# Experts in 32 steps of two row tiles and 8 steps of one, instead of 39 of two

### What is the reference?

```
h = rms_weight * (x * rsqrt(mean(x*x) + 1e-6))
scores = softmax(h @ gate_w.T);  top_w, top_i = top_k(scores, 2);  top_w /= sum(top_w)
a = einsum('th,eih->eti', h, w1);  g = einsum('th,eih->eti', h, w3)
eo = einsum('eti,ehi->eth', silu(a) * g, w2)          # 8 experts, i = 896, h = 256
out = x + sum over the two chosen experts of weight * eo
```

### Which lines change?

- 40 steps in place of 39: 32 of two tiles (here "pairs") and 8 of one tile ("singles"); step n is a single where n % 5 == 2. The table is worked out in two halves, one for the pairs and one for the singles, and SP waits for the second half at step 2. So a routing needs floor(rows / 256) pairs for each expert and at most one or two single tiles more.
- A single step is made the other way round: the 128 rows are stationary and the weights move, in two chunks of 512 and 384 inner columns. The chunk's w1 and w3 parts fill two PSUM banks. Silu and product are made on the whole chunk (`whole`: one chunk in spare space of `slices_f`, one in `zeros`), the result is turned by transposes (`turn_chunk`: four, then three, through the unused output bank of the single step), and ACT and DVE split what was turned. POOL does none of this. Then `down` runs for one tile.
- The order around a single s: its first chunk, the turning of the next step's rows, two downs of step s-1, its second chunk, the last two downs of s-1, the turning of the first chunk. The second chunk is turned after slot 0 of step s+1, and all seven downs of s are run in its slots 1 and 2.
- The slabs: the first slab of s+1 is split on ACT at the end of step s-1 and on DVE in s, the second in s, the third on ACT in slot 0 and on DVE in slot 1 of step s+1. In s+1 the slabs of s+2 are split on ACT in slots 2, 4, 5 and on DVE in slots 3, 5, 6.
- The scatters: in s POOL issues the second tile of s-2; both tiles of s-1 come in slots 2 and 5 of s+1; the tile of s in slot 1 of s+2. Row numbers are kept four deep in place of three.

```diff
-STEPS = (2 * T + NE * (GR - 1)) // GR
+PAIRS, SINGLES, PERIOD, ALONE = 2 * T // GR, NE, 5, 2
+STEPS = PAIRS + SINGLES
+CHUNKS = ((0, 4), (4, 3))
...
+def alone(n):
+    return n % PERIOD == ALONE
...
-    targets = sb("targets", [P, 3, GT], U32)
+    targets = sb("targets", [P, 4, GT], U32)
...
+        def chunk(n, j):
+            k, q, (first, count) = n % 2, slots_until(n) + j, CHUNKS[j]
+            for c in range(2):
+                pe.wait_ge(u_made, bank_had[q][c] + 1)
+                if j == 0:
+                    pe.wait_ge(wlo_made, n * 3 + c + 1)
+                cut = lambda part, kt: part[k][:, c, kt * I + first * P:kt * I + (first + count) * P]
+                terms = [t for kt in range(KD)
+                         for t in split_products(x_hi[:, k, kt, 0:P], x_lo[:, k, kt, 0:P],
+                                                 cut(w_hi, kt), cut(w_lo, kt))]
+                for m, (left, right) in enumerate(terms):
+                    ins = pe.matmul(ps[:, slot_banks[q][c], 0:count * P], left, right,
+                                    start=m == 0, stop=m == len(terms) - 1)
+                ins.then_inc(up_mm, 1)
+
+        def turn_chunk(n, j):
+            pe.wait_ge(u_made, slots_until(n) + j + 1)
+            if j:
+                pe.wait_ge(utlo_made, chunks_until(n) + j)
+            else:
+                pe.wait_ge(eo_made, tiles_until(n - 1))
...
+        def pair(n):
+            behind = n > 0 and alone(n - 1)
+            pe.wait_ge(xlo_made, n * 2 + 2)
             for it in range(KI):
-                up(n, k, it)
-                q = n * KI + it - LAG
-                if q >= 0:
-                    down(q // KI, q // KI % 2, q % KI)
-                if it < KD and not last:
-                    turn_rows(i + k, n + 1, 1 - k, it)
+                up(n, it)
+                if behind and it == 0:
+                    turn_chunk(n - 1, 1)
+                if behind and it in (1, 2):
+                    first, count = CHUNKS[it - 1]
+                    for m in range(first, first + count):
+                        down(n - 1, m)
+                if it >= LAG:
+                    down(n, it - LAG)
+                elif n and not behind:
+                    down(n - 1, KI - LAG + it)
+                if it < KD and n < STEPS - 1:
+                    turn_rows(n + 1, it)
+
+        def single(n):
+            pe.wait_ge(xlo_made, n * 2 + 2)
+            chunk(n, 0)
+            for mt in range(KD):
+                turn_rows(n + 1, mt)
+            for it in (KI - LAG, KI - LAG + 1):
+                down(n - 1, it)
+            chunk(n, 1)
+            for it in range(KI - LAG + 2, KI):
+                down(n - 1, it)
+            turn_chunk(n, 0)
```

More of the change, by code:

```diff
@@ L129, in split_products, with tiles_of, tiles_until, slots_until @@
     return [(hi_l, hi_r), (hi_l, lo_r), (lo_l, hi_r)]
+def alone(n):
+    return n % PERIOD == ALONE
+def tiles_of(n):
+    return 1 if alone(n) else GT
+def tiles_until(n):
+    return sum(tiles_of(m) for m in range(n))
+def slots_until(n):
+    return sum(len(CHUNKS) if alone(m) else KI for m in range(n))
+def pair_slots_until(n):
+    return sum(0 if alone(m) else KI for m in range(n))
+def chunks_until(n):
+    return sum(len(CHUNKS) if alone(m) else 0 for m in range(n))
+def slot_tables():
+    banks, had, slot_of, last, at = [], [], [], {}, 0
+    for n in range(STEPS):
+        for j in range(len(CHUNKS) if alone(n) else KI):
+            mine = [(at + m) % UPS for m in range(2 if alone(n) else 1)]
+            at += len(mine)
+            q = len(banks)
+            had.append([last.get(b) for b in mine])
+            last.update({b: q for b in mine})
+            banks.append(mine)
+            if not alone(n):
+                slot_of.append(q)
+    return banks, had, slot_of
 def attention_phase(nc, ctx, A, scratch):
@@ L1755, in table_vector @@
[L1755 to L1780, removed]
@@ L1792, in sync @@
     def sync(sp):
[L1793 to L1799, removed]
+        for m in range(2):
+            sp.wait_ge(A["scattered"][m], 16 * 2 * QT * (B // 2))
+        sp.wait_ge(padded, 16 * (2 + NE * (B + 1)))
+        load_rows(sp, 0, slice(0, GR))
@@ L1872, in vector @@
-        over_steps(dve, body)
-    def gpsimd(pool):
[L1875 to L1879, removed]
+                        if not alone(n):
+                            lo_of_x(n + 1, mt)
+        def single(n):
+            side(n)
+            lo_of_w(n + 1, 0)
+            chunk_up(n, 0)
+            lo_of_w(n + 1, 1)
+            for mt in range(KD):
+                lo_of_x(n + 1, mt)
+            chunk_up(n, 1)
+            share_of(n)
+            lo_of_chunk(n, 0)
@@ new lines, in vector, with keep_rows @@
+        lo_of_x(0, 0)
+        lo_of_x(0, 1)
+        for n in range(STEPS):
+            if alone(n):
+                single(n)
+            else:
+                pair(n)
+    def gpsimd(pool):
+        def keep_rows(n):
+            k, g = n % 2, tiles_of(n)
+            pool.wait_ge(x_in[k], n // 2 * 16 + 16)
+            if n >= 4:
+                pool.wait_ge(added, 16 * tiles_until(n - 3))
+            pool.tensor_copy(targets[:, n % 4, 0:g], x_raw[:, k, 0:g, ROW]).then_inc(target_kept, 1)
@@ L1945, in put_out, with pair @@
             if n >= 2:
-                act.wait_ge(added, 16 * GT * (n - 1))
-            for t in range(GT):
+                act.wait_ge(added, 16 * tiles_until(n - 1))
+            for t in range(tiles_of(n)):
                 act.activation(eo[:, k, t], ps[:, OUT_BANK + GT * k + t, 0:D], ACT.Copy,
                                scale=shares[:, k, t:t + 1]).then_inc(eo_made, 1)
-        hi_of_x(0, 0, 0)
-        hi_of_x(0, 0, 1)
-        def body(i, k, last):
-            n = i * 2 + k
+        def pair(n):
+            last, behind = n == STEPS - 1, n > 0 and alone(n - 1)
@@ L1956, in body @@
             for it in range(KI):
[L1957 to L1962 removed]
+                silu_of(n, it)
                 if it:
[L1964 removed]
+                    hi_of_u(n, it - 1)
+                if behind and it == 0:
+                    hi_of_chunk(n - 1, 1)
+                    hi_of_w(n, 2)
@@ L1973, in body, with single @@
-            hi_of_u(n, k, KI - 1)
-        over_steps(act, body)
-        put_out(STEPS - 1, (STEPS - 1) % 2)
+                    hi_of_x(n + 1, it // 2)
+            if not last and alone(n + 1):
+                hi_of_w(n + 2, 0)
+            hi_of_u(n, KI - 1)
+        def single(n):
+            tanh_of(n)
+            chunk_silu(n, 0)
+            hi_of_w(n + 1, 1)
+            for mt in range(KD):
+                hi_of_x(n + 1, mt)
+            chunk_silu(n, 1)
+            hi_of_chunk(n, 0)
+            put_out(n - 1)
@@ L1978, in tensor, with turn_rows @@
+        hi_of_x(0, 0)
+        hi_of_x(0, 1)
+        for n in range(STEPS):
+            if alone(n):
+                single(n)
+            else:
+                pair(n)
+        put_out(STEPS - 1)
     def tensor(pe):
-        def turn_rows(i, n, k, mt):
+        def turn_rows(n, mt):
+            k = n % 2
             if mt == 0:
-                pe.wait_ge(x_in[k], i * 16 + 16)
+                pe.wait_ge(x_in[k], n // 2 * 16 + 16)
             if n:
                 pe.wait_ge(xlo_made, n * 2)
-            for t in range(GT):
+            for t in range(tiles_of(n)):
```

334 lines of the change are left out of this document (231 added, 103 removed).

### What did one profiled run look like?

The page is one execution under the profiler, slowest core; times in us unless marked ns, Lnnn a source line. Parts: engine busy times, 40 slices in busy tenths (PEclk is TensorE's granted clock), DMA queues, the critical chain, the costliest instruction groups (busy, mean ns, idle before and its releaser), DMA issues. The chain is left out here.

```text
span 1908.1 us, 36231 instructions
## 1 busy us (share of the span) xinstructions
PE 1771.7 (93%) x12262; PEld 1315.8 (69%) x12262; DVE 1387.2 (73%) x2779; ACT 1231.8 (65%) x2322; POOL 1198.0 (63%) x1116
## 2 busy tenths in 40 slices
PE   3999999999999999999988989829999999999995
PEld 2455555555555555555447888729999999999995
DVE  4888888887878878888736887756666666666662
ACT  2377767776767767677665545417777777777773
POOL 5457555675657755445357556547777777777774
PEclk8799999999999999999999999959999999999998
DMA  6745665646655456655417575646666666666661
GB/s 179 143 110 102 134 148 118 132 111 116 141 120 139 108 114 134 132 120 123 103 40 279 189 256 196 252 158 214 208 208 216 219 215 212 222 209 213 220 211 21
DMA packets 134092, 309.26 MB, mean 162 GB/s; under 512 B 16890, under 2 KB 56954, under 8 KB 133652
## 3 DMA queue, kind: packets, MB, share of 16 engines
q1 hardware_dynamic: 118164, 285.35, 53.2%
q0 software_dynamic: 14304, 18.72, 4.9%
q10 hardware_dynamic: 1440, 2.89, 0.4%
HBM read 196.50 MB, written 110.13 MB: 161 GB/s over the span
## 5 line engine op out<-in xcount | busy, mean ns | idle before, releaser
L776 DVE TENSOR_REDUCE nz<-ps 128x1 f32<-128x512 f32 x1024 | 650.2, 683 | 165.5 <-PE ps L962 163.6
L711 ACT ACTIVATE spare<-ps 128x512 f32<-128x512 f32 x1024 | 571.4, 601 | 259.2 <-PE ps L972 255.0
L1899 POOL TENSOR_TENSOR kq<-slices_f,kq 128x256 fp32r<-128x256 f32 x273 | 375.5, 1382 | 140.8 <-ACT kq L1932 140.8
L972 PEld LDWEIGHTS ps<-kq 52*128 52x128 f32 x1024 | 101.8, 184 | 281.9 <-ACT spare L711 194.2
L962 PE MATMUL ps<-kq 50*128 50x512 f32 x1024 | 262.5, 441 | 16.8 <-DMA kq<-parts_kept 10.3
L972 PE MATMUL ps<-kq 52*128 52x512 f32 x1024 | 268.4, 500 | 9.0 <-ACT spare L711 6.5
L984 PE MATMUL ps<-spare,vaug 128*32 128x512 f32 x2048 | 274.1, 607 | 0.0
L1858 DVE TENSOR_TENSOR slices_f<-ps_f,slices_f 128x256 f32<-128x256 f32 x273 | 115.0, 421 | 199.9 <-ACT slices_f L1961 199.0
L962 PEld LDWEIGHTS ps<-kq 50*128 50x128 f32 x1024 | 195.1, 309 | 36.3 <-issue 18.2
L2001 PE MATMUL ps_f<-kq 128*128 128x256 f32 x1064 | 214.8, 284 | 0.0
L1961 ACT ACTIVATE slices_f<-ps_f 128x256 f32<-128x256 f32 x273 | 104.3, 382 | 124.8 <-PE ps_f L2001 123.7
(11 more groups left out here) (224 smaller groups left out, 3829.7 us busy)
## 6 DMA issues: line engine op xcount, KB each, us to landing
we_raw<-in_experts_w SPq DMA_DIRECT2D x117, 896.0 KB, 4.8
kq<-parts_kept SPq DMA_DIRECT2D x384, 128.0 KB, 4.6
xs<-zeros SPq DMA_DIRECT2D x64, 518.0 KB
parts_kept<-parts SPq DMA_DIRECT2D x64, 512.0 KB, 4.1
x_raw<-xs SPq DMA_DIRECT2D x39, 259.0 KB, 2.8
maxima<-nsplit SPq DMA_DIRECT2D x64, 128.0 KB, 3.5
x<-sum_tok SPq DMA_DIRECT2D x16, 512.0 KB, 2.7
x_tok<-x SPq DMA_DIRECT2D x16, 512.0 KB, 4.0
```

Source lines behind the costliest of these rows:

```text
L711: act.activation(probs[:, e % 8], ps[:, score_bank(e, par)], ACT.Exp, scale=SCALE).then_inc(exp_made, 1)
L776: dve.tensor_reduce(nz[:, g % 2, place:place + 1], ps[:, max_bank(m, par)], AX.X, ALU.max, negate=True).then_inc(max_made, 1)
L972: pe.matmul(ps[:, score_bank(e, par)], kst[block, par, pair, kt * P:(kt + 1) * P], qst[block, par, pair, :], start=True, stop=True).then_i ...
L1899: pool.tensor_tensor(u_lo[:, it], u_f[:, q % UPS], u_hi[:, it].bitcast(F32), ALU.subtract).then_inc(ulo_made, 1)
```

### How fast was the old version?

| | us |
|---|---|
| median of 3 runs | 1913.6 (1913.52 to 1921.25) |
| the profiled execution | 1909.84 |
| its span, first to last instruction | 1908.1 |
| TensorE busy in it | 1771.7 (93%) |
| DVE, ACT, POOL busy | 1387.2, 1231.8, 1198.0 |
| expert phase: first transposes of rows to the end | 1281.4 to 1908.1 |

### What was expected?

PE was taken to bound the expert phase, busy 581.00 of 581.00 us. PE work of -41.0 and waits of +8.0 gave -33.0 us, so 1909.84 became 1876.8; with 3.8 for the median, 1880, range 1867 to 1898.

### Faster or slower?

Faster: a run takes 1.3% less time than it did.

The changed kernel takes 1891.2 us (median of four runs, 1885.91 to 1895.94) against 1914.1 (1913.52 to 1921.25): a ratio of 0.9866, 95% interval 0.9845 to 0.9886. Run again beside the kernel before, it took 1885.39 against 1914.06, ratio 0.9861 (0.9836 to 0.9887). I forecast 1880, between 1867 and 1898.

A forecast was written before the change was run, and what follows sets the result against it.

The forecast's parts named there:

- PE work: Expert phase: 7 fewer pair steps (-108.0), fewer row turnings (-1.8), 8 singles of 8.6 us added (+68.8): -41.0 us.
- First wait: PE, after each single, waits for ACT and DVE before turning the second chunk, partly covered by one `up`: 0.3 us.
- Second wait: PE waits for the second slab's low part, late through ACT's load behind a single (S: single's end on PE): 0.7 us.
- Other parts, costed at nothing: POOL's splits and scatters, slab landings, the table and the tail were all taken to be covered: 0 us.
- Sum of waits: Eight singles, each with waits of 0.3 and 0.7 us on PE: +8.0 us, bounds 0 and 24.
- the first (more waiting than walked): Rival: ACT and DVE behind each single cost PE 2 to 4 us of waiting, 1889 to 1905 us; chance 0.20.
- signs of being wrong: PE waits of 2 us or more, PE waiting for POOL in `down`, ACT for `we_raw`, or clock below 1.00.
- The clock did not fall: Rival: short holes on PE lower its clock, 32 us come back, 1905 to 1912 us; chance 0.04.
- the slower rival: A slab landing late stops ACT, then silu, u and PE's banks; at 15 us landings 1934 us; chance 0.04.

The follow-up runs named there:

- noscat: The changed kernel with the two scatters in each pair behind a single left out, so those outputs are not added: 1873.93 us.
- again: The changed kernel, unedited, measured and profiled once more: 1885.39 us.
- scat04_again: Repeat of the changed kernel with the two scatters behind a single moved from POOL's slots 2 and 5 to 0 and 4: 1871.83 us, ratio 0.9788.

### Why was the prediction right, and where it was off?

- **PE work, -41.0 us**: right. Noscat has -40.8. A single was to be 8.6 us and is 8.61; 512 columns were to cost 0.231 and cost 0.2325; 384 columns, bounded between 0.119 and 0.231 and taken at 0.175, cost 0.174. The spacing of 131 ns in the Trainium skill (page "TensorE: Matmul & The Clock Gate", section "Back-to-back issue gap") does not hold for these fp32r products.
- **First wait, 0.3 us**: 0.10 us of idle in the chain above, with the cover where I put it. That the 0.10 is DVE's doing is not shown.
- **Second wait, 0.7 us**: it stands where I put it, before the second half of the next pair's first `up`, and it is 1.48 us. But its working fails. I had the silu of slot 5 done at S + 14.0; in the trace it begins at 1420.52 and takes 0.37, so it is done at S + 13.2 (S = 1407.70). My own terms give no 14.0 either: 12 us of ACT's work from S + 0.9 end at S + 12.9, and behind PE's `up` (S + 13.1, a hand-over, 0.38) it is S + 13.6. The shares behind it take 0.31 us, where I had 0.77. DVE's pass begins at S + 13.8, and at its 2.01 us would have ended at S + 15.8, ahead of the need (PE stopped for it at 1425.43 - 1.48, S + 16.25). ACT's load, which I took as the cause, would have made no wait at all, and in noscat, with that load unchanged, there is none.
- **The step that failed** is "Other parts, costed at nothing": POOL. I had its 16 us of work in 15.7 and gave it the slack of four slots ahead of `down` as cover. In that pair the cover does protect `down`: of PE's seven waits for POOL none lies there, but six lie in the two pairs ahead of the second and the fifth single and in these singles, up to 0.87 us each. It does not protect DVE, which POOL can hold up: I priced a pass that holds a split, never a split that holds a pass. The 3.88 us above is such a pass. I also gave scatters no price beyond their issue, while POOL waits 25 to 50 us for landings.
- **Sum of waits, +8.0 us**: 9.6 to 15.7 measured (595.5 and 601.6 less 585.9), within my bounds of 0 to 24. The PE work carries the forecast; that the waits came out near it is in part luck, for a wait that I priced by ACT was made by POOL, at the same place and twice the size. The phase fell by 25.1 and 31.2 us in two profiles where I had 33.0. The first median is 11.2 us above the forecast, the second 5.4. In the first profiled execution the phase starts 11 us later than in that of before, in unchanged code.
- **The rivals and the signs**: the first (more waiting than walked) has the size of the first measurement, 1889 to 1905, and not its cause, since ACT and DVE were not late by themselves. Of my signs of being wrong, one appeared: PE waits for POOL in `down`, seven times in the first profile (4.9 us), but only once in again (1.2), as before the change. The clock did not fall, with eight holes of nearly 1.5 us; what the Trainium skill (same page, section "A second HAM failure mode: psum-queue depth-cycling") says of micro-idles does not show here. A slab came late to ACT once, for 1.5 us, which was a sign too: the slower rival's mechanism exists and is small. From the end of one slab wait to the end of the next, a single and its four pairs take 71.4 us four times, 72.0 once and 74.1 twice, where I had 70.1 to 72; the two of 74.1 are those with the six waits for POOL.

### What carries over to other kernels?

When steps are shortened, the side work that is put off into the next step lands on an engine with no spare time, and an engine that it can hold up pays, not only its own consumers. Before placing such work, look at where that engine idles and what runs beside it afterwards. Here POOL idles for 3.8 us ahead of its first split behind a single. With the scatters right behind that split and behind slot 4, the pass of slot 5 stays at 2.01 us and the phase is 0.5 to 1.6 us over noscat's; with the first of them two slots later, PE waits 1.5 us behind every single. And take away the suspected work in one run: noscat gave the floor, against which every placement could be judged.

### What did the runs show of the hardware that I had not expected?

- POOL and DVE hold each other in both directions: a split of 0.74 us took 2.61 beside a pass, and a pass of 2.01 us took 3.88 behind two splits.
- The issue of an indirect scatter takes 1.56 us, and about double when it begins while DVE's pass over a slab is running. In scat04_again, on DVE and on POOL:

```profile
1407.34 2.02 DVE L1902 TENSOR_TENSOR kq<-we_raw,kq 128x1792 fp32r<-128x1792 f32 x1
```

```profile
1407.54 3.25 POOL L2016 DMA_INDIRECT out<-x_tok,targets  x1 [0.15 <-issue]
```

The scatter begins 0.20 us into the pass and ends 1.43 us after it, and the pass itself kept its 2.02 us. In the changed kernel 23 of the 72 scatters begin within a pass over a slab. Each of them ends 1.42 to 1.46 us after the pass, and they take 2.79 us on average; the other 49 take 1.56, none over 1.62. That is all of the rise of the mean issue from 1.56 to 1.95 us. In the kernel before no scatter begins within a pass.

- The attention and dense parts, the same code in all kernels, end anywhere from 1279.3 to 1294.3 us after the start of the span in thirteen profiles, though the expert phase of the kernel before repeats within 0.1 us. The shift is there before the one part that differs, the table: it begins at 1264.2 in again and at 1277.1 in the first profile of the change. What moves them stays open.
